# A two-layer graph and LSTM kernel on one core: the graph stage reads the whole state directly, two of four blocks are normalised by ScalarE, and the second softmax moves among the first pairs' rows

## The chip, the cores and the metric

The kernel runs on one core of one Trainium2 chip. A core has five engines that run side by side, each with its own queue in order: TensorE (PE: matmuls, and PEld, the loads of their stationary operand), VectorE (DVE), ScalarE (ACT), GpSimd (POOL) and SyncE (SP, which here issues the DMAs). They wait for one another through semaphores. The metric is the time of the program on the device in microseconds; lower is better.

## The reference

The input is x of shape (32, 256, 128): 32 graphs of 256 nodes with 128 features, and one adjacency matrix of 256 x 256. Two residual layers follow each other:

```python
x = _layernorm(x + gnn0(x, adj, ...))       # two graph convolutions, then LSTMs over windows of 1 to 4 nodes
x = _layernorm(x + gnn1(x, ..., adj, src, dst))

# gnn0
h = relu(einsum('ts,bsh->bth', adj, x @ Wg0 + bg0))
h = relu(einsum('ts,bsh->bth', adj, h @ Wg1 + bg1))
for p in range(1, 5):                        # last state of a p-step LSTM goes to every p-th node
    h = h.at[:, idx, :].set(lstm_last(windows of h, p))

# gnn1: attention over 256 edges, 4 heads of 32
Xq, Xv = H @ W_lin.T, H @ W_val.T
e  = einsum('behd,hd->beh', leaky_relu(Xq[:, src] + Xq[:, dst], 0.2), a) + log(adj[src, dst] + 1e-8)
attn = softmax of e over the edges that share a src
Y  = segment_sum(attn * Xv[:, dst], src);  return Y @ W_out.T
```

`_layernorm` subtracts the mean and divides by the root of the variance plus 1e-5. The change touches what lies between the last LSTM step and the output, not the convolutions and the LSTMs.

## The kernel before, in words

All work is laid out for 128 partitions. The 32 graphs are taken as 16 pairs (NK = 16); a pair is 2 graphs x 2 blocks of 128 nodes, so four blocks of 128 x 128 (`2 * JT` = 4). The program has four stages: `first` (both convolutions, a pair a round), the 33 LSTM steps, `graph` (first layernorm, gathering of the edge ends, attention scores, values), and `rows` (weighted sum, output product, second layernorm, store). The last two are the ones the change edits. Each stage is a function of a round number i on each engine; one round of an engine works on several pairs at once, each at another step, and the order of the calls in that function is the order in its queue. A helper `stages` runs the first rounds and the last ones unrolled and those between in a hardware loop of two rounds.

*What the last LSTM step leaves.* `h_whole` holds the state as features x nodes x graphs, `[P, T, B]`, so that for one graph neighbouring nodes lie B = 32 numbers apart. DVE writes the last quarter of it in two halves (line 794).

*The graph stage.* ACT copies a pair out of `h_whole` into packed `h_pair` (`pair_of`, line 576), two rounds ahead. PE transposes the four blocks of `h_pair` (`rows_of`, line 1136) into `ps_t`. DVE adds x (`y`, line 906) and takes statistics (`bn_stats` 920, `bn_aggr` 937). ACT takes the square root (620), DVE the reciprocal `rstd` (910), and a round later normalises four blocks into `x1` (929). ACT rounds `x1` to `x1_hi` (609), POOL computes the rest `x1_lo` (458), and PE gathers the edges' ends with both (first part of `graph`, into `ps_gv`; "the gather"). ACT copies the destination part and rounds the sum part, `both_hi` (616, 617), DVE computes `both_lo` (942), PE multiplies by W_lin and W_val, ACT copies the results (600, 602), DVE applies the leaky ReLU (`lr`, 915), and PE makes the scores of the heads. So a steady round of PE is: gather of pair i - 3, transposes of pair i + 1, scores of i - 7, the products of i - 5. The gather also waits until `both_lo` of two pairs before has been taken, because the buffers alternate.

*The two softmaxes.* The scores of 8 pairs make a half. For each half DVE adds the log of the adjacency (`row_scores`), PE turns the scores (`turn_scores`), DVE takes maxima with two scans (`maxima`), ACT the exponential (`exponentials`), DVE sums them with two scans (`exp_sums`), takes `reciprocals` and `weights`, PE turns the weights back (`turn_weights`) and DVE copies them to `attn` (`attn_of`). The first half's parts stand among the last rounds of `graph`. The second half's stand on DVE in one block behind `graph`, and on PE `turn_weights(1)` is at the end of round 3 of `rows`.

*The rows stage.* POOL multiplies values by attention (`vs`, 469), PE scatters (eight records of 128 x 256 a pair) and multiplies by W_out, ACT copies between the two (`yt`, 631), DVE adds into `x1` (`z`, 963), takes statistics, reciprocal and `shift` (971 to 990), ACT normalises (643) and SP stores. Pairs 8 to 15 need the second half's `attn`.

Of the kernel before, what the change touches and what calls it, by code (L numbers as in the profile page):

```python
# [15 lines left out]
ALU = mybir.AluOpType  # L16
# [52 lines left out]
def build(nc, x, adjT, adj, layers, WihT, WhhT, bih, bhh, linear, heads, src, ends, out):  # L69
# [121 lines left out]
    h_pair = [sb("graph", f"h_pair{i}", [P, 2, T]) for i in range(2)]  # L191
# [63 lines left out]
    hp_ready, t_ps, y_ready, stats_ready, mv_ready = (sem(s) for s in ("hp_ready", "t_ps", "y_ready", "stats_ready", "mv_ready"))  # L255
    std_ready, rstd_ready, x1_ready, x1_high, x1_split = (sem(s) for s in ("std_ready", "rstd_ready", "x1_ready", "x1_high", "x1_split"))
    gv_ps, both_high, dst_ready, both_split = (sem(s) for s in ("gv_ps", "both_high", "dst_ready", "both_split"))
    q_ps, q_ready, lr_ready = sem("q_ps"), sem("q_ready"), sem("lr_ready")
    v_ps, v_ready, s_ps = sem("v_ps"), sem("v_ready"), sem("s_ps")
# [26 lines left out]

    def valid(j, n=NK):
        return not isinstance(j, int) or 0 <= j < n
# [20 lines left out]

    SCORES_AT = NK  # L310
# [84 lines left out]
    def _(pool):  # L395
# [58 lines left out]
        def graph(i, par):  # L454
            if valid(i - 2):

                pool.wait_ge(x1_high, i - 1)
                nc.gpsimd.tensor_tensor(x1_lo[par][:, :, :], x1[:, bass.ds(i - 2, 1)].rearrange("p k g d -> p (k g) d"),  # L458
                                        x1_hi[par][:, :, :].bitcast(F32), ALU.subtract).then_inc(x1_split, 1)

        stages(pool, NK, 2, 4, graph)
# [29 lines left out]
    def _(act):  # L491
# [81 lines left out]
        def pair_of(j, par):  # L573

            ge(act, t_ps, j - 1)
            nc.scalar.copy(h_pair[par][:, :, :], h_whole[:, :, bass.ds(j * 2, 2)].rearrange("f t b -> f b t")
                           ).then_inc(hp_ready, 1)


        act.wait_ge(sum_ready, SUMS)  # L580
        act.wait_ge(last_h, len(JW[SK]))
        pair_of(0, 0)
        pair_of(1, 1)

# [10 lines left out]
        def graph(i, par):  # L595
# [9 lines left out]
            if valid(i - 2):  # L605

                act.wait_ge(x1_ready, i - 1)
                ge(act, gv_ps, i - 3)
                nc.scalar.copy(x1_hi[par][:, :, :], x1[:, bass.ds(i - 2, 1)].rearrange("p k g d -> p (k g) d")).then_inc(x1_high, 1)  # L609
            if valid(i + 2):  # L610
                pair_of(i + 2, par)
            if valid(i - 4):
# [4 lines left out]
                nc.scalar.copy(both_hi[par][:, :, :], ps_gv[par][:, :, 0:E]).then_inc(both_high, 1)  # L617
            if valid(i):
# [3 lines left out]
        stages(act, NK, 6, 8, graph, ahead=2)  # L622

        exponentials(1)

        def rows(i, par):
            if valid(i - 2):
# [26 lines left out]
    def _(dve):  # L654
# [245 lines left out]
        def graph(i, par):  # L900
            if valid(i):
# [3 lines left out]
                ge(dve, x1_ready, i - 1)  # L905
                nc.vector.tensor_tensor(y[par][:, :, :].rearrange("p g d -> p (g d)"), ps_t,
                                        xs[par][:, :, :, :].rearrange("p b j d -> p (b j d)"), ALU.add).then_inc(y_ready, 1)
            if valid(i - 1):
                dve.wait_ge(std_ready, i)
                nc.vector.reciprocal(rstd[1 - par][:, :], std[1 - par][:, :]).then_inc(rstd_ready, 1)  # L910
            if valid(i - 6):
# [4 lines left out]
                                               in1=qs[par][:, :, :], op0=ALU.mult, op1=ALU.max).then_inc(lr_ready, 1)  # L916
            if valid(i):
# [4 lines left out]
            if valid(i - 1):  # L922
                dve.wait_ge(rstd_ready, i)
                dst_rows = x1[:, bass.ds(i - 1, 1)].rearrange("p k g d -> p (k g) d")
                for g in range(2 * JT):
                    if g == 2 * JT - 1 and valid(i):

                        dve.wait_ge(stats_ready, i + 1)
                    last = nc.vector.tensor_scalar(dst_rows[:, g, :], y[1 - par][:, g, :], mv[1 - par][:, g, 0:1],  # L929
                                                   rstd[1 - par][:, g:g + 1], ALU.subtract, ALU.mult)  # L930
                last.then_inc(x1_ready, 1)
            if valid(i):

                if isinstance(i, int) and i == 0:
                    dve.wait_ge(stats_ready, 1)
# [67 lines left out]
    def _(pe):  # L1003
# [205 lines left out]
        def rows(i, par):  # L1209
# [17 lines left out]
            if isinstance(i, int) and i == 3:  # L1227
                turn_weights(1)
# [53 lines left out]
```

## Time and profile before

| | |
|---|---|
| time, three runs | 502.3 us median (502.25 to 504.05) |
| profiled execution, its own time | 502.6 us |
| its span, first to last instruction | 500.8 us |
| mean granted TensorE clock | 0.97 |
| PE busy | 457.8 us, 91% |
| PEld busy | 387.5 us, 77% |
| DVE busy | 375.7 us, 75% |
| ACT busy | 311.3 us, 62% |
| POOL busy | 99.5 us, 20% |
| `h_pair` copies on ACT, 16 | 1.14 us each |
| normalisation into `x1` on DVE, 64 blocks | 29.2 us in all (line 929) |
| `x1_lo` on POOL, 16 | 1.30 us each |

The page divides the span into 40 slices of 12.5 us. The LSTM ends at 352 us, the graph stage runs to about 444, the rows stage to the end. In the page a digit is the busy share of a slice in tenths; PE shows 9 through the steady part of both stages and less at 352 and at 450. A record of a matmul is modelled, two that follow each other overlap in the records, so the pace is read from the starts. "PEclk" is the clock that was granted, 1.00 being 2.4 GHz and 0.50 being 1.2 GHz.

### The profile page before, as it was taken

The page shows a single profiled execution, that of the slowest core. Times are in us where ns is not written, and L with a number is a line of the kernel's source. Part 1 is how long each engine was busy: PE and PEld are TensorE (multiplying, and loading weights), DVE is VectorE, ACT ScalarE, POOL GpSimd, SP SyncE. Part 2 cuts the span into 40 slices and gives each one's busy share as a digit, 9 for nine tenths or more (in the row PEclk, how much of TensorE's full clock was granted, in tenths as well). Part 3 has the DMA queues.
Part 4 walks back from the last instruction along what each step waited for, and adds up shares of the span by engine and source line. Part 5 has one row for each costly group of instructions (what it writes and reads, how often), then busy time and mean ns, then how long its engine had stood idle before and what let it go on. Part 6 is the DMA issues. An engine that isn't in the chain of part 4 may idle for free. (4 is left out here: it accounts for less than half of the span.)

```text
span 500.8 us, 7465 instructions
## 1 busy us (share of the span) xinstructions
PE 457.8 (91%) x2418; PEld 387.5 (77%) x2418; DVE 375.7 (75%) x767; ACT 311.3 (62%) x446; POOL 99.5 (20%) x105
## 2 busy tenths in 40 slices
PE   5999997889969999999999999997489999988992
PEld 5898986767857787878899878875268898977991
DVE  2777777389684679778576867646799999678886
ACT  4676665578643675564656455544778876724897
POOL 3445457000000000000001033101133223124320
PEclk9999999999988999999999999999589999989997
DMA  5621220000000000000000000000222110000223
GB/s 192 209 64 49 56 59 5 1 0 0 1 0 0 1 1 1 0 2 0 0 1 1 1 1 1 0 1 1 63 63 64 50 56 0 2 2 0 105 97 134
DMA packets 8522, 16.09 MB, mean 32 GB/s; under 512 B 1456, under 2 KB 1840, under 8 KB 8240
## 3 DMA queue, kind: packets, MB, share of 16 engines
q1 hardware_dynamic: 8496, 15.75, 9.7%
q8 instruction: 15, 0.25, 0.2%
q14 instruction: 11, 0.09, 0.1%
HBM read 11.56 MB, written 4.19 MB: 31 GB/s over the span
## 5 line engine op out<-in xcount | busy, mean ns | idle before, releaser
L565 ACT ACTIVATE gate<-ps,bias_gate 128x1024 f32<-128x1024 f32 (+1 forms) x115 | 119.3, 1087 | 61.9 <-PE ps L1005 60.5
L1005 PE MATMUL ps<-hT_hi,wl_hi 128*128 128x512 f32 (+1 forms) x230 | 73.7, 403 | 6.8 <-DVE adj_edge L740 4.2
L1005 PE MATMUL ps<-hT_hi,wl_lo 128*128 128x512 f32 (+1 forms) x230 | 73.0, 400 | 0.0
L1005 PE MATMUL ps<-hT_lo,wl_hi 128*128 128x512 f32 (+1 forms) x230 | 69.3, 401 | 0.1
L810 DVE TENSOR_TENSOR gate<-gate,tanh_c 128x1024 f32<-128x1024 f32 (+1 forms) x31 | 36.9, 1190 | 38.7 <-ACT tanh_c L542 38.6
L452 POOL TENSOR_TENSOR h_whole<-hT_hi,hT_lo 128x1024 f32<-128x1024 f32 x6 | 16.0, 2658 | 245.9 <-PE ps L1005 245.9
L1005 PEld LDWEIGHTS ps<-hT_hi,wl_hi 128*128 128x128 f32 x230 | 43.1, 191 | 18.2 <-issue 6.1
L1005 PEld LDWEIGHTS ps<-hT_lo,wl_hi 128*128 128x128 f32 x230 | 43.4, 191 | 11.5 <-DVE hT_lo L828 0.6
L1005 PEld LDWEIGHTS ps<-hT_hi,wl_lo 128*128 128x128 f32 x230 | 43.7, 192 | 10.8
L542 ACT ACTIVATE tanh_c<-cell 128x1024 f32<-128x1024 f32 (+1 forms) x24 | 24.5, 1022 | 35.9 <-DVE cell L775 19.3
L777 DVE TENSOR_TENSOR gate<-gate 128x1024 f32<-128x1024 f32 (+1 forms) x16 | 19.3, 1208 | 28.5 <-ACT gate L565 28.5
L1005 PE MATMUL ps<-h_rec_hi,wl_hi 128*128 128x512 f32 (+1 forms) x128 | 38.9, 385 | 0.1
L1005 PE MATMUL ps<-h_rec_hi,wl_lo 128*128 128x512 f32 (+1 forms) x128 | 38.4, 381 | 0.0
L1005 PE MATMUL ps<-h_rec_lo,wl_hi 128*128 128x512 f32 (+1 forms) x128 | 35.7, 380 | 0.0
L458 POOL TENSOR_TENSOR x_lo<-x,x_hi 128x512 fp32r<-128x512 f32 x16 | 20.9, 1303 | 61.6 <-ACT x_hi L609 61.6
L1005 PE MATMUL ps<-scatter,vs 128*128 128x256 f32 x128 | 31.4, 393 | 0.0
L929 DVE TENSOR_SCALAR x<-y,mv,rstd 128x128 f32<-128x128 f32 (+1 forms) x64 | 29.2, 515 | 0.0
L1005 PEld LDWEIGHTS ps<-h_rec_hi,wl_hi 128*128 128x128 f32 x128 | 24.0, 190 | 5.4 <-DVE h_rec_hi L813 0.6
L412 POOL TENSOR_TENSOR x_lo<-xs,x_hi 128x512 fp32r<-128x512 f32 x16 | 20.7, 1291 | 36.3 <-ACT x_hi L503 36.3
L1005 PEld LDWEIGHTS ps<-h_rec_hi,wl_lo 128*128 128x128 f32 x128 | 23.9, 189 | 4.6
L1005 PEld LDWEIGHTS ps<-h_rec_lo,wl_hi 128*128 128x128 f32 x128 | 23.6, 188 | 4.6 <-DVE h_rec_lo L825 0.2
L1005 PEld LDWEIGHTS ps<-scatter,vs 128*128 128x128 f32 x128 | 24.2, 199 | 3.2 <-POOL vs L469 0.2
(161 smaller groups left out, 971.3 us busy)
## 6 DMA issues: line engine op xcount, KB each, us to landing
xs<-in_x SPq DMA_DIRECT2D x32, 256.0 KB, 2.6
out<-res SPq DMA_DIRECT2D x14, 256.0 KB, 2.0
wl_raw<-in_WihT SPq DMA_DIRECT2D x1, 1024.0 KB, 5.0
wl_raw<-in_WhhT SPq DMA_DIRECT2D x1, 1024.0 KB, 5.5
out<-res_last SPq DMA_DIRECT2D x2, 256.0 KB, 2.0
adjT_raw<-in_adjT SPq DMA_DIRECT2D x1, 256.0 KB, 2.6
adj_raw<-in_adj SPq DMA_DIRECT2D x1, 256.0 KB, 2.9
layers_raw<-in_layers SPq DMA_DIRECT2D x1, 192.5 KB, 4.0
```

Source lines behind the costliest of these rows:

```text
L412: nc.gpsimd.tensor_tensor(x_lo[par][:, :, :, :], xs[par][:, :, :, :], x_hi[par][:, :, :, :].bitcast(F32), ALU.subtract).then_inc(x_split, 1)
L452: nc.gpsimd.tensor_tensor(whole, hi.bitcast(F32), lo.bitcast(F32), ALU.add).then_inc(sum_ready, 1)
L458: nc.gpsimd.tensor_tensor(x1_lo[par][:, :, :], x1[:, bass.ds(i - 2, 1)].rearrange("p k g d -> p (k g) d"), x1_hi[par][:, :, :].bitcast(F32 ...
L542: nc.scalar.activation(flat(tanh_c[par], st["nw"]), flat(cell_of(st, par), st["nw"]), ACT.Tanh).then_inc(tanh_ready, 1)
L565: nc.scalar.activation(flat(gate[g][par], nw), ps[:, 2 * g:2 * g + 2, 0:nw * HB], GATE_FUNC[g], bias=bias_gate[:, p - 1, r:r + 1]).then_in ...
L777: nc.vector.tensor_tensor(gg, gi, gg, ALU.mult).then_inc(in_gate, 1)
L810: nc.vector.tensor_tensor(go, go, th, ALU.mult).then_inc(h_ready, 1)
L929: last = nc.vector.tensor_scalar(dst_rows[:, g, :], y[1 - par][:, g, :], mv[1 - par][:, g, 0:1], rstd[1 - par][:, g:g + 1], ALU.subtract, ...
L1005: return nc.tensor.matmul(out_, lhsT, rhs, start=start, stop=stop, skip_group_check=True)
```

## The change

In the graph stage `h_pair` and its copy are gone: PE transposes straight from `h_whole`, its stationary operand having neighbours 32 numbers apart. ACT normalises blocks 0 and 1 of each pair (`ACT_GROUPS` = 2) by an activation with scale `rstd` and bias `shift`, which POOL computes as -mean x rstd; DVE normalises blocks 2 and 3. On DVE the normalisation now stands before the statistics of the next pair, and `both_lo` between the statistics and their aggregation. POOL's `x1_lo` waits for the DVE part of the next pair's normalisation. All four engines run the graph stage unrolled (`straight`). The second softmax's parts are spread over rounds 3 to 7 of `rows` on DVE, its exponential is in round 4 on ACT, and `turn_weights(1)` at the end of round 6 on PE. The loop over `rows` on PE and the rest of that stage begin after these rounds.

```diff
{DIFF}
```

What stands in VectorE's queue in one unrolled round of the graph stage (y1 is the sum of the current pair, x1 the normalised previous pair, `both_lo` of an earlier pair), before:

```order
L906 TENSOR_TENSOR y1<-ps,xs1 128x512
L910 RECIPROCAL rstd0<-std0 128x4
L915 SCALAR_TENSOR_TENSOR lr1<-qs1 128x512
L920 BN_STATS stat1<-y1 128x6 x4
L929 TENSOR_SCALAR x1<-y0,mv0,rstd0 128x128 x4
L937 BN_AGGR mv1<-stat1 128x2 x4
L942 TENSOR_TENSOR both_lo1<-ps,both_hi1 128x512
```

and after:

```order
L918 TENSOR_TENSOR y1<-ps,xs1 128x512
L923 RECIPROCAL rstd0<-std0 128x4
L928 SCALAR_TENSOR_TENSOR lr1<-qs1 128x512
L934 TENSOR_SCALAR x1<-y0,mv0,rstd0 128x128 x2
L940 BN_STATS stat1<-y1 128x6 x4
L945 TENSOR_TENSOR both_lo1<-ps,both_hi1 128x512
L953 BN_AGGR mv1<-stat1 128x2 x4
```

The normalisation has two instructions in place of four and stands ahead of the statistics; `both_lo` has moved ahead of the aggregation.

ScalarE's queue behind the last LSTM step, before:

```order
L576 COPY h_pair0<-h_whole 128x512
L576 COPY h_pair1<-h_whole 128x512
L589 ACT_TABLE_LOAD
L589 ACTIVATE log_adj<-adj_edge 128x2
L576 COPY h_pair0<-h_whole 128x512
L620 ACT_TABLE_LOAD
L620 ACTIVATE std0<-mv0,eps_ln 128x4
L576 COPY h_pair1<-h_whole 128x512
L620 ACTIVATE std1<-mv1,eps_ln 128x4
L609 CAST x1_hi0<-x1 128x512
```

and after:

```order
L594 ACT_TABLE_LOAD
L594 ACTIVATE log_adj<-adj_edge 128x2
L631 ACT_TABLE_LOAD
L631 ACTIVATE std0<-mv0,eps_ln 128x4
L626 ACTIVATE x1<-y0,shift0,rstd0 128x128 x2
L631 ACTIVATE std1<-mv1,eps_ln 128x4
L615 CAST x1_hi0<-x1 128x512
```

The copies that stood before the table loads are gone; activations into x1 stand between one square root and the next.

VectorE's queue from the second softmax on (the scan rows are `run_f` and `run_b`, x1<-ps,x1 is the sum of a pair in the rows stage), before:

```order
L872 TENSOR_TENSOR top<-run_f,run_b 64x256
L873 TENSOR_TENSOR top<-ps,top 64x256
L879 SCALAR_TENSOR_TENSOR run_f<-same,ex 64x256
L880 SCALAR_TENSOR_TENSOR run_b<-same,ex 64x256
L881 TENSOR_TENSOR run_b<-run_b,ex 64x256
L882 TENSOR_TENSOR den<-run_f,run_b 64x256
L885 RECIPROCAL rden<-den 64x256
L888 TENSOR_TENSOR weight<-ex,rden 64x256
L895 COPY attn<-ps 128x16x4 x2
L963 TENSOR_TENSOR x1<-ps,x1 128x512
L977 BN_STATS stat0<-x1 128x6 x4
L990 BN_AGGR mv0<-stat0 128x2 x4
```

and after:

```order
L883 TENSOR_TENSOR top<-run_f,run_b 64x256
L884 TENSOR_TENSOR top<-ps,top 64x256
L972 TENSOR_TENSOR x1<-ps,x1 128x512
L986 BN_STATS stat0<-x1 128x6 x4
L999 BN_AGGR mv0<-stat0 128x2 x4
L890 SCALAR_TENSOR_TENSOR run_f<-same,ex 64x256
L891 SCALAR_TENSOR_TENSOR run_b<-same,ex 64x256
L892 TENSOR_TENSOR run_b<-run_b,ex 64x256
L893 TENSOR_TENSOR den<-run_f,run_b 64x256
L972 TENSOR_TENSOR x1<-ps,x1 128x512
L980 RECIPROCAL rstd0<-std0 128x4
L986 BN_STATS stat1<-x1 128x6 x4
```

The maxima are still first; the sums of exponentials now stand behind the first pair's sum and statistics, and reciprocal and weights behind the second pair's.

## Rows read from the trace of the kernel before

**Rows 1.** Stretch: length, PE, PEld, DVE, ACT, POOL (instructions), clock, DMA share, GB/s
```profile
361.00:366.00 5.00, 4.55 (x13) 3.27 (x12) 5.00 (x20) 2.67 (x4) 2.50 (x2) 0.50 0.35 95
...
386.00:391.00 5.00, 5.00 (x34) 4.43 (x33) 5.00 (x16) 4.13 (x8) 1.61 (x2) 1.00 0.16 53
...
445.00:448.00 3.00, 3.00 (x9) 2.42 (x10) 2.19 (x4) 0.05 (x1) 0.93 (x1) 0.50 0.00 0
```

**Rows 2.** Timeline, one steady round, PE: start us, us, engine, line, operation
```profile
384.08 0.71 PE L1005 MATMUL ps<-gather,x_hi 128*128 128x512 f32 x2
...
386.03 0.60 PE L1136 MATMUL ps<-ident,h_pair 128*128 128x128 f32 x4
...
386.46 0.95 PE L1005 MATMUL ps<-head_raw,lr 128*128 128x4 f32 x8
...
388.87 0.71 PE L1005 MATMUL ps<-gather,x_hi 128*128 128x512 f32 x2
```

**Rows 3.** Timeline, the next round: POOL and DVE start together
```profile
390.52 1.30 POOL L458 TENSOR_TENSOR x_lo<-x,x_hi 128x512 fp32r<-128x512 f32 x1 [3.39 <-ACT x_hi L609]
...
390.56 2.12 DVE L929 TENSOR_SCALAR x<-y,mv,rstd 128x128 f32 x4
```

**Rows 4.** Timeline of DVE, first pairs
```profile
357.75 0.18 DVE L910 RECIPROCAL rstd<-std 128x4 f32<-128x4 f32 x1 [1.18 <-ACT std L620]
...
358.60 1.10 DVE L929 TENSOR_SCALAR x<-y,mv,rstd 128x128 f32<-128x128 f32 x4
...
361.39 1.66 DVE L929 TENSOR_SCALAR x<-y,mv,rstd 128x128 f32<-128x128 f32 x4
```

**Rows 5.** Timeline of ACT, first pairs
```profile
356.12 1.28 ACT L620 ACT_TABLE_LOAD   x1
```

**Rows 6.** Timeline of PE, first gathers; in brackets idle time and its releaser
```profile
352.79 1.09 PE L1136 MATMUL ps<-ident,h_pair 128*128 128x128 f32 x4 [5.08 <-ACT h_pair L576]
...
362.25 1.22 PE L1005 MATMUL ps<-gather,x_hi 128*128 128x512 f32 x2 [0.45 <-POOL x_lo L458]
...
370.91 0.70 PE L1005 MATMUL ps<-gather,x_hi 128*128 128x512 f32 x2 [2.04 <-DVE both_lo L942]
...
379.30 0.70 PE L1005 MATMUL ps<-gather,x_hi 128*128 128x512 f32 x2 [0.39 <-DVE both_lo L942]
```

**Rows 7.** Instructions on tile h_pair: duration ns min/median/max
```profile
L1136 PEld LDWEIGHTS ps<-ident,h_pair x64: 138/140/231, 352.8 to 415.1; 128*128 128x128 f32 x64
...
L576 ACT COPY h_pair<-h_whole x16: 1051/1140/1164, 351.6 to 409.4; 128x512 f32<-128x512 f32 x10, 128x512 f32 x6
```

**Rows 8.** Instructions of line 609, a packed read of 512 columns
```profile
L609 ACT CAST x_hi<-x x16: 601/622/633, 360.2 to 427.5; 128x512 fp32r<-128x512 f32 x10, 128x512 fp32r x6
```

**Rows 9.** Timeline of PE, last LSTM steps: two instructions a line
```profile
335.45 0.61 PE L1005 MATMUL ps<-h_rec_lo,wl_hi 128*128 128x512 f32 x2
335.90 0.65 PE L1005 MATMUL ps<-hT_hi,wl_hi 128*128 128x512 f32 x2
336.38 0.65 PE L1005 MATMUL ps<-hT_hi,wl_lo 128*128 128x512 f32 x2
```

**Rows 10.** Timeline of PE, end of graph stage and first rows
```profile
445.31 6.74 PE L1005 MATMUL ps<-scatter,vs 128*128 128x256 f32 x24
...
454.46 0.34 PE L1198 MATMUL ps<-ident,weight 64*128 64x64 f32 x2 [1.52 <-DVE weight L888]
...
467.93 1.89 PE L1005 MATMUL ps<-scatter,vs 128*128 128x256 f32 x8
```

**Rows 11.** Timeline of DVE, second softmax
```profile
449.19 1.35 DVE L880 TENSOR_TENSOR_SCAN run_b<-same,ex 64x256 f32<-64x256 f32 x1
...
451.02 1.15 DVE L882 TENSOR_TENSOR den<-run_f,run_b 64x256 f32<-64x256 f32 x1
```

**Rows 12.** Timeline of DVE, last pairs
```profile
491.29 0.66 DVE L963 TENSOR_TENSOR x<-ps,x 128x512 f32<-128x512 f32 x1
...
493.44 0.66 DVE L963 TENSOR_TENSOR x<-ps,x 128x512 f32<-128x512 f32 x1
```

More of the change, by code:

```diff
@@ L285, in stages, with straight @@
             body(i, i % 2)
+    def straight(n, last, body):
+        for i in range(n + last):
+            body(i, i % 2)
     def valid(j, n=NK):
@@ L571, in _ @@
                 tanh_cell(n)
[L573 to L583, printed above, removed]
         act.wait_ge(last_h, len(JW[SK]) + 1)
@@ L617, in graph @@
                 nc.scalar.copy(both_hi[par][:, :, :], ps_gv[par][:, :, 0:E]).then_inc(both_high, 1)
+            if valid(i - 1):
+                act.wait_ge(g_shift, i)
+                for g in range(ACT_GROUPS):
+                    last = nc.scalar.activation(x1[:, i - 1, g, :], y[1 - par][:, g, :], ACT.Identity,
+                                                bias=shift[1 - par][:, g:g + 1], scale=rstd[1 - par][:, g:g + 1])
+                last.then_inc(x1_scalar, 1)
             if valid(i):
@@ L620, in graph @@
                 nc.scalar.activation(std[par][:, :], mv[par][:, :, 1], ACT.Sqrt, bias=eps_ln[:, :]).then_inc(std_ready, 1)
-        stages(act, NK, 6, 8, graph, ahead=2)
-        exponentials(1)
+        straight(NK, 6, graph)
         def rows(i, par):
+            if isinstance(i, int) and i == 4:
+                exponentials(1)
             if valid(i - 2):
@@ L921, in graph @@
                 last.then_inc(stats_ready, 1)
[L922 to L935, printed above, removed]
-                for g in range(2 * JT):
-                    last = nc.vector.bn_aggr(mv[par][:, g, :], stat[par][:, g, :])
-                last.then_inc(mv_ready, 1)
             if valid(i - 4):
@@ L948, in graph @@
                     part(0)
-        stages(dve, NK, 6, 8, graph)
+        straight(NK, 6, graph)
         attn_of(0)
-        for part in (row_scores, maxima, exp_sums, reciprocals, weights, attn_of):
-            part(1)
+        row_scores(1)
         def rows(i, par):
@@ L991, in rows @@
                 last.then_inc(zmv_ready, 1)
+            for at, part in ((3, maxima), (4, exp_sums), (5, reciprocals), (5, weights), (7, attn_of)):
+                if isinstance(i, int) and i == at:
+                    part(1)
         stages(dve, NK, 5, 8, rows)
@@ L1203, in _ @@
             pe.wait_ge(gate_sb[g], STEPS[-1]["full"] + 1 if g == GATE_F else NS)
+        pe.wait_ge(sum_ready, SUMS)
+        pe.wait_ge(last_h, len(JW[SK]) + 1)
         rows_of(0, 0)
-        stages(pe, NK, 7, 10, graph, ahead=1)
+        straight(NK, 7, graph)
         turn_scores(1)
```

41 lines of the change are left out of this document (32 added, 9 removed).

## The prediction

> **What bounds the kernel now.** I read the page first: TensorE (PE) busy 91% of the span, VectorE (DVE) 75%, ScalarE (ACT) 62%. The change touches only the last 150 us, so next came the busy times by stretch. In a steady round of the graph stage PE is busy 5.00 of 5.00 us and DVE is too, at granted clock 1.00 [rows 1]. Which of the two is the bound decides most of the answer. In the timeline of PE a round runs from one gather to the next, 384.08 to 388.87, 4.79 us, group on group with no gap shown [rows 2]; from the fifth gather at 379.30 [rows 6] to 388.87 are two rounds of 4.79. DVE in the same round is full but elastic: the four normalising instructions take 2.12 us because the first waits for POOL's subtraction, started 0.04 us before it [rows 3], where the same four took 1.10 us with POOL idle [rows 4]. So steady rounds are bound by PE, and DVE has 1 us of slack in them that it spends waiting. The timeline of PE then shows where the stage is not full: 5.08 us before the first transpose, the chain up to the first gather at 362.25, 2.04 us before the third gather, 0.39 before the fifth [rows 6], and at the end the second softmax, 1.52 us [rows 10].
>
> **The change, part by part.** The sum is made against the profiled execution's own 502.6 us (span 500.8 and 1.8 around it), 0.3 above the median of 502.3; I let that difference stand.
>
> *Copies of the pair go, two groups of four move from DVE to ACT, POOL makes the shifts.* ACT loses 16 x 1.14 us [rows 7] and gains 32 activations. DVE loses more: 4 normalisations that took 2.12 become 2, some 0.55 by the 1.10 for four [rows 4], and POOL's subtraction now waits for them, so it no longer stalls them. In ten steady rounds this buys nothing, since PE sets their pace. Hidden there too are the new waits: POOL's two 128x1 shifts, the activations behind them, and the square root queued behind the activations on ACT. ACT was busy 4.13 of 5.00 with the copy in it [rows 1], and two 128x128 activations (484 ns each on the page, in the last layer) are shorter than the copy. If that cover were gone the chain square root, reciprocal, shifts, activations, some 2.2 us, would still be under half a round. A DVE that waits less is worth at most 0.01 us a round, 4.80 against 4.79.
>
> *The start.* This is where it pays. PE now waits for the last state itself, not for a copy: first transposes at about 352.25 in place of 352.79 [rows 6]. The Sqrt table load at 356.12 stood behind a third copy and held the first square root until 357.4 [rows 5]; both table loads now run while PE and DVE make the first pair, and that square root waits only for the statistics, at 355.4. The first reciprocal comes at 355.95 instead of 357.75, the first normalisation at 356.2 instead of 358.60 and the second pair's at about 358.75 instead of 361.39 [rows 4]. The low part of pair 0 on POOL must now wait for that second normalisation, 359.35, so it ends at 360.8 and the first gather starts at 360.85, not 362.25: 1.4 us. The third gather waited 2.04 us for both_lo of pair 0 [rows 6], which stood last in DVE's round. Now it stands ahead of the aggregation, 2.8 us after PE's transposes of pair 4, which follow the first gather group. That group took 3.6 us at the granted clock of 0.50, which lasted to 366 [rows 1]. If the clock rises at the same moment as before, the third gather starts at 368.2; if it rises as long after the first gather as before (364.7), at 367.8; if it is up from the first gather, at 366.9. Against 370.91 that is 2.7, 3.1 or 4.0; I take 3.3. The fifth gather's wait, 0.39 in the row and 0.63 by pace (it follows a group of eight that took 0.81), goes as well, since both_lo no longer stands behind the stretched normalisation. Start: -4.0 (-3.3 to -4.6).
>
> *Transposes from the whole state.* Each now loads its stationary operand from h_whole with 256 bytes between neighbours instead of a packed copy. No row shows PE loading weights so. The nearest rows: ACT's copy, which reads just that pattern, takes 1.14 us for 512 elements [rows 7], where a packed one takes 0.62 [rows 8], 1.0 ns more an element. PE itself, streaming 512 columns in 16 separate runs, needs 0.48 for two instructions, and 0.45 for packed ones [rows 9]: 16 jumps cost some 16 ns, again 1.0 ns each. A transpose's load is 0.140 us long [rows 7], of which the pace shows at most 0.107 (0.43 for four [rows 2]) to be occupied, and it lies under the previous matmul of 0.107. With 1 ns for each of 127 jumps on a load that I put at half of that, 0.054, it would take 0.18 and show: three of the four exceed their cover by 0.07, the first lies under the gather. That is 0.22 us a round. The least is 0 (the load stays under its matmul; a gain is excluded, since the matmul alone sets 0.107), the most is the whole cost of ACT's reading, 0.26 for 128 elements, 0.155 over cover in four loads, 0.62 a round. The value I take is PE's own, 0.22, over the ten rounds that PE bounds: +2.2 (0 to +6.2). In the first four rounds the clock is low and others wait, so it hides.
>
> The Trainium skill ("SBUF — State Buffer", section on the DMA port swizzle) says that SBUF is read in 16-byte lines, that a line must be hit at least twice to hide its latency and that fp32 may be strided over four elements for free. It speaks against this edit, in the direction of the two rows above. Its direction alone would give the slower rival below; if a transposing load hits each line twice, it would give the lower end.
>
> *The second softmax among the first rows.* Before, PE did three scatter groups and one product, stood 1.52 us for the weights and went on 9.4 us after 445.31 [rows 10], at 2.62 a pair. Now it goes straight on and meets the wait three pairs later. I walked DVE's new order from 445.31 as zero. Maxima to 2.6. Pair 0's sum and statistics can only start when the first product is out, 7.7, and fill DVE to 9.6. The sums of exponentials stand behind it. Four instructions of 2.3 us in all, they meet POOL's multiplications twice, as they do before, where one scan took 1.35 for 0.68 and one sum 1.15 for 0.42 [rows 11]: to 13.5. Pair 1 to 16.0, a pair being 2.15 at least [rows 12] and its shift caught once by POOL. Reciprocal and weights to 18.4. PE reaches turn_weights at 15.3 and stands 3 us. It resumes with the scatter of pair 6 at 18.7, before at 17.4; attn and the first multiplication of the second half then push pair 8 from 22.6 (467.93 [rows 10]) to about 24.4. So the move loses 1.8 where PE's clock is 0.50 in the first scatter group, as it was from 445 to 448 [rows 1]. If PE finds the clock at full there, all of this is 1.6 earlier against the same reference: +0.2. Ends: -0.8 (no collision with POOL) and +3.5 (the clock drops in the 3 us stand and a stretch as long runs at half). I take +1.1. DVE, which now lags by two pairs, has 0.4 a pair to catch up and does so before the tail; the tail from the last scatter on is unchanged.
>
> *Unrolling* replaces loop bodies by straight code: nothing on PE, which shows no gap at loop ends. *Sum:* 502.6 - 4.0 + 2.2 + 1.1 = 501.9.
>
> **The rivals.** (1) *The strided load is hidden and the softmax fits*: the load stays under the matmul (0) and the clock is full at the first scatter (+0.2): 502.6 - 4.0 + 0.2 = 498.8. For it: a load of 0.140 has a matmul of 0.27 recorded beside it [rows 7]; against: both stride rows. (2) *Slower: the transposes become PE's price.* Place: four weight loads a round in the ten rounds that PE bounds. Price 0.62 a round, +6.2: 502.6 - 4.0 + 6.2 + 1.1 = 505.9. It decides from 0.29 a round on, where ten rounds eat the 2.9 that start and softmax leave. For it: PE has no slack there; against: PE's own jumps cost less. (3) *The new stand before turn_weights lowers the clock*: the softmax at +3.5, 502.6 - 4.0 + 2.2 + 3.5 = 504.3. For it: from 445 the clock was 0.50, behind a stretch of broken work [rows 1]; against: after the 1.52 us stand PE went on at the pace of the full clock [rows 10]. (4) *The change shortens steady rounds after all*, if DVE is what paces PE: ten rounds at 4.5 would give 499. Against it: each group follows the last at its own length [rows 2].
>
> **How the numbers follow.** Forecast case 0.42, at 501.9, own range 500 to 503.8; rival 1 0.29, rival 2 0.13, rival 3 0.12, rival 4 0.04. About 0.5% (2.5 us) is what a measurement can tell from no change: faster is below 499.8, slower above 504.8. Rivals 1 and 4 are faster, with a little of the forecast case; rival 2 is slower, and part of rival 3 and of the forecast case's edge. Faster 0.34, same 0.46, slower 0.20. The range of 8 in 10, 498.2 to 505.8, reaches past the load hidden and up to the load at ACT's price.
>
> **What would show it.** The first gather 1.4 and the third some 3 us earlier after the last state; the pace from gather to gather, 4.79 if the load is hidden, 5.0 as I have it, 5.4 for rival 2, with four transposes taking 0.43, 0.65 or 1.05; normalising instructions of DVE at 0.33 each in every round; a stand of PE of about 3 us before the transposes of the weights, and the clock behind it. A start that gains under 2 us, steady rounds under 4.7, or weights ready before PE asks would prove me wrong.

## The result and the profile after

The changed kernel takes 499.88 us in the median of seven runs (496.73 to 501.07); the kernel before, on the same chip, 502.38 (502.25 to 504.69). The ratio is 0.9932, with a 95% interval of 0.9912 to 0.9952: 0.7% faster. The medians by themselves differ by 2.5 us or 0.5%; the kernel before spreads further upwards. The forecast was 501.9. The profiled execution has a span of 498.1 us against 500.8, the mean clock is 0.97 in both.

The two traces are best compared by marks on TensorE, counted from the end of the last write of `h_whole` (352.09 before, 351.73 after; the change touches nothing ahead of it, so its 0.36 is not the change's). All in microseconds, from the starts of records; the last column is taken to the end of the span.

| | 1st gather | 3rd | 5th | first scatter | last scatter, from the first | from there to the end |
|---|---|---|---|---|---|---|
| before | 10.16 | 18.82 | 27.20 | 93.22 | 40.96 | 14.56 |
| changed | 8.65 | 16.25 | 24.03 | 89.64 | 41.81 | 14.91 |
| difference | -1.51 | -2.57 | -3.17 | -3.58 | +0.85 | +0.35 |

With the 0.36 the differences make the -2.7 of the spans. The gain lies where the graph stage starts; nothing in its steady rounds has moved. The page's groups of the changed kernel:

```profile
PE 458.6 (92%) x2418; PEld 388.6 (78%) x2418; DVE 356.7 (72%) x735; ACT 308.1 (62%) x462; POOL 109.7 (22%) x137
```

VectorE has lost 19 us of work, GpSimd has 10 more, TensorE as much as before. The timeline of TensorE in the changed kernel, start (columns as in [rows 2], idle time before and its releaser in brackets):

```profile
351.88 1.08 PE L1147 MATMUL ps<-ident,h_whole 128*128 128x128 f32 x4 [4.52 <-DVE h_whole L805]
...
360.38 1.22 PE L1017 MATMUL ps<-gather,x_hi 128*128 128x512 f32 x2 [1.02 <-POOL x_lo L475]
...
367.98 0.70 PE L1017 MATMUL ps<-gather,x_hi 128*128 128x512 f32 x2 [0.32 <-POOL x_lo L475]
...
375.76 0.71 PE L1017 MATMUL ps<-gather,x_hi 128*128 128x512 f32 x2
```

Against [rows 6]: the 2.04 us before the third gather are 0.32, the 0.39 before the fifth are gone. That the first gather comes earlier has its reason in ScalarE's timeline of the changed kernel (the waits before the third and the fifth belong to VectorE's order, as the run without the copy will show):

```profile
352.47 1.28 ACT L631 ACT_TABLE_LOAD   x1
355.04 0.30 ACT L631 ACTIVATE std<-mv,eps_ln 128x4 f32<-128x4 f32 x1 [1.29 <-DVE mv L953]
```

The table for the square root was loaded at 356.12 before [rows 5]; now it is there before the statistics are. And a steady round of TensorE in the changed kernel:

```profile
380.56 0.71 PE L1017 MATMUL ps<-gather,x_hi 128*128 128x512 f32 x2
...
382.50 0.61 PE L1147 MATMUL ps<-ident,h_whole 128*128 128x128 f32 x4
382.95 0.95 PE L1017 MATMUL ps<-head_raw,lr 128*128 128x4 f32 x8
...
385.35 0.71 PE L1017 MATMUL ps<-gather,x_hi 128*128 128x512 f32 x2
```

From gather to gather 4.79 us, and the four transposes, now with a strided stationary operand, are followed after 0.45 us, where [rows 2] have 0.43. VectorE in the same rounds now waits, two normalisations in 0.60 where four took 2.12 [rows 3]:

```profile
385.36 0.69 DVE L928 SCALAR_TENSOR_TENSOR lr<-qs 128x512 f32<-128x512 f32 x1 [0.76 <-ACT qs L605]
385.97 0.60 DVE L934 TENSOR_SCALAR x<-y,mv,rstd 128x128 f32<-128x128 f32 x2
```

The second softmax in the changed kernel, TensorE and VectorE:

```profile
441.37 6.72 PE L1017 MATMUL ps<-scatter,vs 128*128 128x256 f32 x24
...
458.42 0.34 PE L1209 MATMUL ps<-ident,weight 64*128 64x64 f32 x2 [1.57 <-DVE weight L899]
...
464.75 1.56 PE L1017 MATMUL ps<-scatter,vs 128*128 128x256 f32 x6 [0.32 <-POOL vs L486]
```
```profile
449.09 0.69 DVE L972 TENSOR_TENSOR x<-ps,x 128x512 f32<-128x512 f32 x1 [5.11 <-PE ps L1017]
...
451.70 1.35 DVE L891 TENSOR_TENSOR_SCAN run_b<-same,ex 64x256 f32<-64x256 f32 x1
...
456.20 1.71 DVE L896 RECIPROCAL rden<-den 64x256 f32<-64x256 f32 x1
```

TensorE stands 1.57 us for the weights as it stood 1.52 before [rows 10], only later, and then 0.32 us more for GpSimd's first multiplication with the new attention. And VectorE, which has the sums of the exponentials to do, stands idle for 5.11 us ahead of the first pair's sum. That idle time is what one of the experiments uses.

### The profile page after: what moved, and what is told of

Its sections match the earlier page's. It is cut to its first block and busy times, and to the rows that moved or that the text cites. A ratio compares the mean times of both kernels' runs of the same rounds, so it can differ in the third digit from the quotient of the medians.

```text
span 498.1 us, 7359 instructions
## 1 busy us (share of the span) xinstructions
PE 458.6 (92%) x2418; PEld 388.6 (78%) x2418; DVE 356.7 (72%) x735; ACT 308.1 (62%) x462; POOL 109.7 (22%) x137
## 5 line engine op out<-in xcount | busy, mean ns | idle before, releaser
L486 POOL TENSOR_TENSOR vs<-values,attn 128x512 f32 (+1 forms) x16 | 17.5, 1098 | 38.1 <-PE ps L1017 23.8
L537 ACT ACTIVATE h<-h 128x512 f32<-128x512 f32 x16 | 10.1, 633 | 25.1 <-DVE h L695 25.1
```

The source lines that it names most:

```text
L486: nc.gpsimd.tensor_tensor(vs[par][:, :, :].rearrange("p g (h d) -> p (g h) d", h=NH), values[:, bass.ds(i, 1)].rearrange("p k g (h d) -> p ...
L537: nc.scalar.activation(h1[par][:, :], h1[par][:, :], ACT.Relu).then_inc(h1_ready, 1)
```

## The experiments

My theory after the comparison (A): the start gives 3.6 us, most of it because the copy no longer stands in front of the first square root; the strided load costs TensorE nothing; the moved softmax costs 0.9. The rivals were that the moved softmax helps (B), that the stride does cost something and a freer VectorE hides it (C), that VectorE is the bound (D, G), and that the reordering is the gain, or is worth nothing alone (E).

**The two halves of the change.** In `e1_graph_only` the changed kernel has its second softmax back where it was:

```diff
-        row_scores(1)
+        for part in (row_scores, maxima, exp_sums, reciprocals, weights, attn_of):
+            part(1)
...
-            if isinstance(i, int) and i == 6:
+            if isinstance(i, int) and i == 3:
                 turn_weights(1)
```

> The changed graph stage with the second softmax where it was before the change (all of it ahead of the first pair's sum, the transposes of the weights after the third scatter group). Theory A (the start gives 3.6 us, the moved softmax loses 0.9 us, the strided load costs nothing): the last scatter group starts 41.0 us after the first, as before the change, not 41.8; the time is 0.9 us under the changed kernel, 499.0, a ratio to the kernel before of 0.993 or a little under (0.9914 if the changed kernel is at 0.9932). Theory B (the new place of the softmax is worth something and the rest of the gain is the graph stage): no lower than the changed kernel, 499.9 or more. The stand of TensorE before the transposes of the weights is again about 1.5 us.

Measured: 498.71 us, ratio 0.9914 (0.9887 to 0.994), first scatter at 89.67, the last 41.06 behind it.

`e2_soft_only` is the other half, the kernel before with the softmax moved:

> The kernel before with nothing changed but the second softmax, moved between the first pairs' rows as in the change. Theory A: 0.9 us slower than before, 503.3 (ratio 1.0018), with the scatter group of pair 8 at 23.4 us after the first one (before 22.6) and the last at 41.8 (before 41.0). Theory B: 502.4 or less, the last scatter group no later than 41.0 us after the first.

Measured: 503.6 us, ratio 1.0012 (0.9994 to 1.003); pair 8 at 23.26, last scatter at 41.70. In both comparisons the marks put the move at about 0.75 us (41.81 against 41.06, 41.70 against 40.96), a loss. By the time alone the second one could be nothing. B falls.

**The copy alone.** `e4_copy_only` takes the copy out of the kernel before. For that TensorE's graph stage alone is unrolled and waits for the last state itself; all else is as before:

```diff
-            if valid(i + 2):
-                pair_of(i + 2, par)
...
-                    last = nc.tensor.transpose(ps_t[:, c:c + P], h_pair[par][:, b, t * P:(t + 1) * P], ident[:, :])
+                    last = nc.tensor.transpose(ps_t[:, c:c + P], h_whole[:, t * P:(t + 1) * P, bass.ds(j * 2 + b, 1)].rearrange("f t b -> f (t b)"), ident[:, :])
```

> The kernel before without the pair's copy: TensorE transposes straight from the whole state (its graph stage unrolled for that, on TensorE alone); normalisations, order of VectorE and softmax as before. Theory A (the strided load of the weights is hidden under the matmul before it): the pace from gather to gather stays at 4.79 to 4.80 us with four transposes in 0.43, and the first gather comes some 1.5 us earlier after the last state, while the third still waits for the low part of pair 0 that stands last in VectorE's round; 500.7 us, ratio 0.997. Theory C (the stride costs, and the changed kernel only hides it because VectorE is freer there): pace 5.0 or more, and 502 or more. If the reordering had no part in the gain, this kernel would be as fast as the changed graph stage alone, about 499.

Measured: 499.49 us, ratio 0.9932 (0.9906 to 0.9957). TensorE and ScalarE in this kernel:

```profile
359.95 1.22 PE L992 MATMUL ps<-gather,x_hi 128*128 128x512 f32 x2 [0.50 <-POOL x_lo L458]
...
368.60 0.70 PE L992 MATMUL ps<-gather,x_hi 128*128 128x512 f32 x2 [1.17 <-DVE both_lo L929]
...
376.99 0.70 PE L992 MATMUL ps<-gather,x_hi 128*128 128x512 f32 x2 [0.36 <-DVE both_lo L929]
```
```profile
352.42 1.28 ACT L607 ACT_TABLE_LOAD   x1
354.94 0.30 ACT L607 ACTIVATE std<-mv,eps_ln 128x4 f32<-128x4 f32 x1 [1.24 <-DVE mv L924]
```

The first gather comes 1.89 us earlier than before (8.27 after the last state), and from there on everything does: third gather -1.90, fifth -1.89, first scatter 91.18, which is -2.04. The waits for `both_lo` that VectorE's order causes are still there. The pace is 4.79 to 4.82 with VectorE as full as before, so C falls. The time is 1.2 us better than I expected (1.9 by the ratio, since the kernel before had a median of 503.26 in this series), and 0.8 of that I do not put down to the edit: the clock stayed at full at the first scatter group (second group 0.87 us behind it, where it is 1.71 in the kernel before), so the last scatter is 40.17 behind the first in place of 40.96.

Two things come earlier here, and no run parts them. TensorE's first transposes start 0.15 us after the last state and not 0.70, and the table for the square root is loaded at 352.42, 0.74 after the last state, where it was 4.03, so that the square root waits only for the statistics (1.24).

**The reordering with the copy.** `e3_packed` is the changed kernel with `h_pair` and its copies back in ScalarE's rounds.

> The changed kernel with ScalarE's packed copy of each pair put back (two ahead of the first transposes, the others in ScalarE's rounds), all else as changed. Taking the copy out of the kernel before brought the first scatter group from 93.2 to 91.2 us after the last state; the changed graph stage has it at 89.6. Theory A (copy and reordering add up, the strided load is free): first scatter group at 91.7 after the last state (89.6 + 2.0), pace from gather to gather 4.79, 2.0 us slower than the changed kernel, 501.9 (ratio 0.997). Theory C (the strided load costs something in the rounds that TensorE bounds): the pace is shorter than 4.79 with the packed copy. Theory E (the reordering is worth nothing without the earlier start): no better than before, ratio 1.000 or more.

Measured: 503.39 us, ratio 1.0005 (0.9986 to 1.0024), first scatter at 93.32. Part of that I had made myself: its first copy waited for the whole of the last state, the kernel before starts it with the first half. `e9_packed_half` mends this:

```diff
-        act.wait_ge(last_h, len(JW[SK]) + 1)
+        act.wait_ge(last_h, len(JW[SK]))
         pair_of(0, 0)
         pair_of(1, 1)
```

> As the run with the packed copy put back (1.0005), but the first two copies start when the first half of the last state is there, as in the kernel before; in that run they waited for the whole of it, which put the first transposes 1.29 us after the last state instead of 0.70. Theory A2 (the reordering needs the earlier square root: with the copies the square root of pair 0 is again late behind the third copy and its table load): 0.6 us less than that run, first gather at 10.5, first scatter at 92.7 after the last state against 93.2 before and 89.6 changed; so the reordering alone gives 0.5 where it gives 1.5 without the copies; time 502.8, ratio 0.9990 to 1.000. Theory A (the two add up): first scatter at 91.7.

Measured: 502.7 us, ratio 0.9997 (0.998 to 1.0014), first gather at 10.54, first scatter at 92.35. The marks are from an execution of 500.18, the fastest of the twelve, with a mean clock of 0.974 where the others have 0.964 or 0.971. ScalarE in this kernel:

```profile
353.65 1.05 ACT L594 COPY h_pair<-h_whole 128x512 f32<-128x512 f32 x1
354.73 1.28 ACT L644 ACT_TABLE_LOAD   x1
356.02 0.30 ACT L644 ACTIVATE std<-mv,eps_ln 128x4 f32<-128x4 f32 x1
```

Third copy, table load, square root: the queue of [rows 5] again. So by the first scatter the copy alone is worth 2.04, the reordering (with ScalarE's share) alone 0.87, the two together 3.58. They are worth 0.7 more together than apart: by the marks A's plain sum and E are both wrong, and A2 is nearly right (it had 0.5 for the reordering). The time alone can't tell the reordering from nothing, and should not: this kernel also has the moved softmax (0.75) and a tail that is 0.35 longer, which together take the 0.87 back. In rounds behind the start the packed copy bought nothing: 4.80 from gather to gather.

**All four blocks on VectorE.** `e6_norm_dve` keeps the change's order but takes the shifts from GpSimd and the activations from ScalarE:

```diff
-                for g in range(ACT_GROUPS, 2 * JT):
+                for g in range(2 * JT):
```

> The changed kernel with all four groups of a pair normalised on VectorE again; no shifts on GpSimd and no normalising activations on ScalarE; order and the rest as changed. Theory A (the rounds are bound by TensorE, ScalarE's share of the normalisation buys nothing there and something at the start, where two more instructions of VectorE and the square root behind them delay the first low part): pace 4.79, the first gather 0.8 us later after the last state (9.4 in place of 8.65), the first scatter at 90.5 in place of 89.6, 0.9 us slower than the changed kernel, 500.8 (ratio 0.995). Theory G (VectorE becomes the bound again without ScalarE's help): pace 4.9 or more, and 502 or more. If the chain through GpSimd's shifts cost more than it saved, this would be faster than the changed kernel.

Measured: 499.3 us, ratio 0.993 (0.9907 to 0.9952); first gather 9.57, first scatter 90.78, pace 4.79. The marks bear A out: ScalarE's half of the normalisation is worth 1.14 us, all of it at the start; G falls. The time doesn't show it, because in this kernel too the clock stayed at full at the first scatter (last scatter at 40.78, not 41.81). That is more than one lucky execution: five of its six timed executions have a mean clock of 0.973, as the profiled one has, where five of seven of the changed kernel have 0.970. Without the marks I would have called that half of the change worthless.

**The strided load by itself.** `e5_probe` adds, behind the last product of the changed kernel, loads with nothing to cover them:

```diff
+            for n in range(48):
+                mm(ps[:, 4, 0:4], ahead[:, n * P:(n + 1) * P], ident[:, 0:4], True, True)
+            for n in range(48):
+                mm(ps[:, 4, 4:8], wide(n), ident[:, 0:4], True, True)
```

Here `ahead` is the whole state read in a row and `wide(n)` one graph's 128 nodes, as the change reads them.

> The changed kernel with a measurement behind its last product on TensorE, results unused: in turn 48 four-column matmuls whose stationary operand is packed (128 neighbouring elements of the whole state) and 48 whose operand is strided as in the change (256 bytes between elements), three times; then 32 transposes of each kind, three times. The time is longer by the probe and says nothing else. Here nothing covers the load. Theory A (the strided load is some 0.05 us longer, the 0.140 to 0.190 of the load's record, and hidden in the kernel): the strided four-column matmuls follow each other about 0.05 us slower than the packed ones, the transposes at 0.107 us both. Theory F (the load is no slower at all, only its record is): both at the same pace. By the price of my prediction, 0.127 a load, strided would be 0.13 slower; by ScalarE's price 0.26.

Measured, the transposes (packed is line 1253, strided line 1255), timeline and records by tile:

```profile
489.31 119.97 PE L1017 MATMUL ps<-ident,h_whole 128*128 128x4 f32 x576
...
618.14 3.66 PE L1253 MATMUL ps<-ident,h_whole 128*128 128x128 f32 x32
621.63 3.75 PE L1255 MATMUL ps<-ident,h_whole 128*128 128x128 f32 x32
625.22 3.66 PE L1253 MATMUL ps<-ident,h_whole 128*128 128x128 f32 x32
```
```profile
L1253 PEld LDWEIGHTS ps<-ident,h_whole x96: 139/142/375, 608.9 to 628.5; 128*128 128x128 f32 x96
...
L1255 PEld LDWEIGHTS ps<-ident,h_whole x96: 187/194/196, 614.4 to 632.1; 128*128 128x128 f32 x96
```

Thirty-two packed transposes take 3.49 us from start to start, 32 strided ones 3.59: 0.109 and 0.112 a transpose. The load's record is 0.05 us longer, but only 0.003 of it shows in the pace, 0.2 us over all 64 transposes of the kernel. The four-column matmuls ran at half clock almost throughout and showed 0.2133 packed and 0.2165 strided a record, which I took for the same 3 ns. `e10_probe_full` made the probe short, strided first:

> The changed kernel with 40 four-column matmuls behind its last product, in turn five with a strided and five with a packed stationary operand, short enough to lie before the clock falls. In the long probe the strided load cost 0.003 us a load more than the packed one, uncovered, at the granted clock of 0.50 (0.2165 against 0.2133) and in transposes at full clock (0.1125 against 0.1092); four-column matmuls with a packed operand followed each other in 0.112 at full clock. Theory A3 (the stride costs 3 ns a load at either clock): strided 0.115 at full clock. By the 0.05 longer record: 0.16.

That expectation was wrong. The first ten strided records, 488.91 to 491.07, at a granted clock of 1.00, follow each other in 0.2165 us, and the ten packed ones behind them, still at full clock, in 0.112:

```profile
488.90:491.00 2.10, 2.10 (x13) 2.10 (x11) 1.96 (x11) 2.09 (x7) 0.00 (x0) 1.00 0.28 108
491.20:492.20 1.00, 1.00 (x11) 1.00 (x10) 0.91 (x6) 0.35 (x2) 0.00 (x0) 1.00 0.12 33
```

(Windows of this kernel, columns as in [rows 1]: a record ends the first window every 0.2 us, the second every 0.1.) So an ordinary fp32 matmul pays 0.105 us a load record for this stride at full clock, and the strided load takes 0.2165 at either clock; at half clock the packed one takes 0.2133 and hides the difference. A stream of transposes pays 0.003 for the same address pattern. The two probes differ in more than the form, though: the ordinary matmuls had 4 moving columns and the transposes 128. With packed loads the transposes already follow each other in 0.109, so a shorter load could grow up to that without showing, and their pace bounds the strided load at 0.112 and doesn't measure it. That bound is still half of the 0.2165 of the ordinary matmul; whether form or columns make the difference no run here tells.

**A better place for the softmax.** `e7_soft_early` puts the sums of the exponentials into the 5.11 us in which VectorE stands:

```diff
-            for at, part in ((3, maxima), (4, exp_sums), (5, reciprocals), (5, weights), (7, attn_of)):
+            for at, part in ((3, maxima), (3, exp_sums), (4, reciprocals), (4, weights), (5, attn_of)):
...
-            if isinstance(i, int) and i == 4:
+            if isinstance(i, int) and i == 2:
                 exponentials(1)
...
-            if isinstance(i, int) and i == 6:
+            if isinstance(i, int) and i == 5:
                 turn_weights(1)
```

> The changed kernel with the second softmax earlier in the same rows: the exponentials ahead of the first yt on ScalarE, their sums on VectorE before the first pair's sum (which cannot start until 7.7 us after the first scatter), reciprocals and weights behind the first pair, attn behind the second; TensorE's transposes of the weights one pair earlier. Theory A (what costs is that sums, pair 1, reciprocals and weights stand behind the wait for the first product, so that TensorE stands 1.6 us and the second half's first multiplications are late): the weights are ready about 11 us after the first scatter, before TensorE asks at 12.7, no stand, the scatter group of pair 8 at 21.3 (changed kernel 23.4), and 2.0 us less than the changed kernel, 497.9 (ratio 0.989). Rival D (VectorE is the bound in these rows, its 3.5 us of softmax count wherever they stand): the first pairs' sums are late instead, TensorE waits for them, and the gain is under 0.8 us, 499.1 or more.

Measured: 497.5 us, ratio 0.9892 (0.9866 to 0.9918). TensorE and VectorE in this kernel:

```profile
452.96 1.05 PE L1017 MATMUL ps<-lin_raw,yt 128*128 128x128 f32 x8
453.94 0.34 PE L1209 MATMUL ps<-ident,weight 64*128 64x64 f32 x2
454.21 1.99 PE L1017 MATMUL ps<-scatter,vs 128*128 128x256 f32 x8
```
```profile
446.86 1.15 DVE L893 TENSOR_TENSOR den<-run_f,run_b 64x256 f32<-64x256 f32 x1
448.88 0.69 DVE L972 TENSOR_TENSOR x<-ps,x 128x512 f32<-128x512 f32 x1 [0.86 <-PE ps L1017]
```

TensorE has no stand at all from 0.4 us before the first scatter to 44 us behind it, and VectorE is even 0.86 us early for the first pair. D falls. The last scatter is 39.36 behind the first, 2.45 less than in the changed kernel; the expected place of pair 8 was 21.3, measured 21.02.

**The first pair.** `e8_first_pair` builds on that and splits pair 0 one step earlier. `high_of` and `low_of` are the old lines as functions:

```diff
+            if i == 1:
+                high_of(0, 0)          # ScalarE, ahead of the square root of pair 1
...
+            if i == 1:
+                low_of(0, 0)           # GpSimd, ahead of the shifts of pair 1
...
-                if valid(i - 1):
+            if j > 0 and valid(j + 1):
-                    pool.wait_ge(x1_ready, i)
+                pool.wait_ge(x1_ready, j + 2)
```

> The kernel with the early softmax (the last one of the call before, 0.989) and one more edit: the split of pair 0 into high and low part one step earlier, ScalarE's high part ahead of the square root of pair 1, GpSimd's low part ahead of the shifts of pair 1 and without its wait for pair 1's normalisation. Theory A (that wait and the place behind the square root hold the first gather): first gather at 7.6 us after the last state in place of 8.65, the third at 15.5 in place of 16.25, first scatter 0.7 earlier, at 88.9, and 0.7 us less than the early softmax alone, 496.8 (ratio 0.9875). Rival: the second pair's chain, later by 0.4, or the low clock that lasts until 13.6 us after the first transposes, takes it back: third gather no earlier, no difference.

Measured: 495.16 us, ratio 0.984 (0.9818 to 0.9863). TensorE in this kernel:

```profile
358.63 1.22 PE L1026 MATMUL ps<-gather,x_hi 128*128 128x512 f32 x2
...
363.01 0.73 PE L1026 MATMUL ps<-gather,x_hi 128*128 128x512 f32 x2 [0.65 <-POOL x_lo L480]
...
365.63 0.73 PE L1026 MATMUL ps<-gather,x_hi 128*128 128x512 f32 x2
```

First gather at 7.76, third at 14.76, first scatter at 88.01: 1.67 before the kernel with the early softmax, where I had expected 0.7. The first gather gained the 0.9 nearly as expected and now waits for nothing. The rest I put down to the clock. It came up about 361.1 here, 10.1 us behind the first transposes, in the changed kernel at 365.65, 13.8 behind, so that the second gather group runs at full clock. All five timed executions have a mean clock of 0.973 or more, against at most 0.969 in the kernel with the early softmax, so this too is not one lucky execution:

```profile
360.00:361.00 1.00, 1.00 (x4) 0.50 0.00 0
361.00:362.00 1.00, 1.00 (x7) 0.91 0.12 14
```

This version is 1.6% faster than the kernel before and 0.9 points more than the change gave.

**Twice the same kernel.** `e11_after_again` and `e12_copy_again` ask what of a profile belongs to the kernel.

> The changed kernel once more. Whether what its profile showed beside the edits belongs to it or to one execution: the granted clock at half for 3.4 us from the first scatter group on (second group 1.71 us behind the first, last one at 41.8), and the last scatter 14.05 us before the end. If the clock there is chance, the second group may follow in 0.87 and everything behind is 0.8 earlier.

Measured: 498.8 us. The last state ends at 350.80; then 8.66, 16.26, 24.05 and 89.68 for the gathers and the first scatter (8.65, 16.25, 24.03, 89.64 the first time), half clock at the first scatter again, last scatter 41.62 behind, and 14.91 to the end again. The marks of this kernel repeat within 0.05 us up to the first scatter.

> The kernel before without the pair's copy, once more. In its profile the clock stayed at full at the first scatter group (second group 0.87 us behind the first, last one at 40.2 in place of 41.0), behind the same groups and gaps of TensorE as in the kernel before, where it fell. If that is chance, it may be at half this time; if it belongs to the kernel, it is full again.

Measured: 502.43 us, 3 more than the median of the same kernel. The last state ends at 353.27, 1.6 later than the first time, before anything that was edited. The first gather is at 8.10 and the first scatter at 91.01, where they were at 8.27 and 91.18: the marks of this program repeat within 0.17 only. So the copy is worth 2.0 to 2.2 us, and what copy and reordering give together beyond their sum is 0.5 to 0.7. The clock is full at the first scatter again. But behind the stand for the weights it is at half in this execution, and wasn't in the other:

```profile
452.66 0.40 PE L1184 MATMUL ps<-ident,weight 64*128 64x64 f32 x2 [1.89 <-DVE weight L875]
...
453.00:456.00 3.00, 3.00 (x8) 0.50 0.00 0
456.00:457.00 1.00, 1.00 (x8) 0.90 0.00 0
```

The last scatter is 41.82 behind the first, where it was 40.17: 1.65 us for the same program with the same stand.

## Why the prediction was right, and where it was wrong

The forecast was 2.0 us too high. Its terms were -4.0, +2.2 and +1.1; the runs show -3.6, 0 and +0.8, and 0.35 at the end that it had as nothing. The result lies in the wide range (498.2 to 505.8), but just outside the forecast case's own (500 to 503.8): I forecast 0.7 us less than the profiled execution before, and it is 2.7 less. What happened is rival 1's hidden load with the forecast's late softmax.

*What bounds it* was right: TensorE sets the steady rounds, at 4.79 us with four or with two normalisations on VectorE, with and without the copy. Rival 4 falls.

*The start, -4.0*, was -3.6, with the right mechanism. First transposes 0.15 after the last state, first square root without the table load in front of it, first gather 1.5 earlier (1.4 forecast). Of the three cases for the third gather the least came true, as the clock rose at 365.65, near the 366 of the kernel before: 2.57 earlier, where I took 3.3 from the middle. In that term the wait that took over wasn't `both_lo` but POOL's low part of pair 2, held by transposes that queue behind the first gather group at half clock. The fifth gather's 0.6 came as forecast, and 0.4 more at a later wait for `both_lo` that my rows had not covered (in the kernel before the 14th gather starts at 422.38, 0.14 after `both_lo` ends).

*The strided transposes, +2.2*, is the step that failed; it is the term that was mis-sized, and it measured 0 in the pace (0.2 us by the probe). I priced a jump at 1.0 ns from ScalarE's copy and from TensorE's moving operand, and neither is a transposing load. (The upper end was mis-sized as well: 1.14 us for 512 elements is 0.285 for 128, not 0.26.) The lower end of my bounds was right and so was the fact that speaks for it, the matmul of 0.107 that covers the load; but I took the middle because two rows agreed on a price. That price doesn't carry over: the probe shows that the same stride costs an ordinary matmul 0.105 a load, near the 0.127 that I had worked out, and the pace of the transposes 0.003. The Trainium skill ("SBUF — State Buffer", the note on SBUF cachelines in the section on the DMA port swizzle) says that a line of 16 bytes must be hit twice and that each crossing pays. The ordinary loads agree with it at full clock, the transposing ones don't, and at half clock neither shows it. Rival 1, with the load hidden, had this part right, rival 2 falls.

*The second softmax, +1.1*, was +0.75 to 0.85, by the steps named: product at 7.7, the sums behind pair 0, a stand of TensorE before the weights, pair 8 late. But the stand was 1.57 and not 3 us: the sums met GpSimd once and not twice (12.6 instead of 13.5), the weights came at 17.0 instead of 18.4. The clock was at half at the first scatter, and for that case I had a loss of 1.8 (pair 8 at 24.4; it came at 23.4). The 1.1 came close only because it lay between the two cases. The full-clock case was mis-sized too: I had 1.6 for the clock, and the kernels that kept it gained 0.8 to 1.4. Rival 3 did not happen in this kernel; the second execution of the copy-only kernel shows that it can.

*The tail, 0*, was 0.35, and it repeats (14.91 in both executions of the changed kernel, 14.56 before). Two waits stand there, one of ScalarE for a store whose buffer it needs, and one of VectorE ahead of the last pair but one:

```profile
491.42 1.65 ACT L654 ACTIVATE res<-x,shift,rstd 128x128 f32<-128x128 f32 x4 [0.65 <-DMA out<-res]
```
```profile
488.47 2.87 DMA out<-res
491.46 0.18 DVE L980 RECIPROCAL rstd<-std 128x4 f32<-128x4 f32 x1 [0.45 <-issue]
```

The stores land in a median of 2.0 us, this one took 2.87. But the store is not what sets the 0.35. `e9_packed_half` has a tail of 14.91 and no such wait, and the early softmax has the wait (0.32) and a tail of 14.55. What the five profiles with 14.91 share (both of the changed kernel, `e1_graph_only`, `e3_packed`, `e9_packed_half`) is VectorE's stand of 0.45: the reciprocal comes 8.27 after the last scatter, and 7.92 in the kernel before and in the early softmax. All five have the changed graph stage. What holds VectorE there the profile doesn't name, and no run tried it; the cause stays open.

## What to carry to other kernels

Ahead of a stage that starts cold, look at what stands in the queue in front of the first small result that all others wait for: here copies and a table load before the first transposes and one square root were worth 2 us, while the sixteen copies themselves, 18 us of ScalarE, were worth nothing in steady rounds. When work is moved to "between" other work, put it where its engine stands idle and not where the code has a gap: the same softmax cost 0.75 us behind the wait for the first product and saved 1.7 ahead of it (last scatter at 41.8, 41.1 and 39.4). A price for a strided read holds for the kind of instruction that it was read from, so probe the one that you will use, or keep both ends of the estimate.

## What was not expected of the hardware

- In the long probe the granted clock fell to 0.50 about 493.5, while four-column matmuls followed each other without a gap, and stayed there for 119 us, TensorE's records busy throughout. It rose about 613.0, after transposes of 128 columns had begun at 609.1:

```profile
500.00:600.00 100.00, 100.00 (x466) 0.50 0.00 1
613.00:632.00 19.00, 19.00 (x174) 1.00 0.00 1
```

- A stand of TensorE before the weights of 1.5 to 1.9 us was followed by full clock in eleven profiles and by half clock in one, of a program that had kept full clock the time before. And behind the same groups and gaps ahead of the first scatter (gaps of 0.23 and 0.62 us in the last 4 us, in every kernel) the clock was at half there in nine of fourteen profiles, at full in four, and fell one group later in one. The changed kernel showed half in all four of its profiles (two with a probe behind), the copy-only one full in both. It is worth 0.8 to 1.4 us, as much as most of the edits here, so two versions are to be compared by their marks and not by one time.
- The mean granted clock of the timed executions sorts their times. In the last series the kernel before took 501.93 to 502.65 us in the nine executions at 0.970 or 0.971, and 503.46 to 504.94 in the eight at 0.963 to 0.965. A median of such a mix moves with how many fall on either side.
- Everything ahead of the last state, the same program in all of them, ended between 350.70 and 353.27.
